# A two-layer decoder block on 8 cores: six weight subtractions on GpSimd instead of VectorE, context products in steps of one pair, context rows requested first

## The chip, the cores and the metric

The program runs on the 8 cores of one Trainium2 chip. Every core does the same work on 4 of the 32 batches and needs nothing from the others. A core has five engines, each with an instruction stream of its own that runs strictly in order: TensorE (PE, matrix products and transposes), VectorE (DVE), ScalarE (ACT), GpSimd (POOL) and SyncE (SP, which here only asks for transfers). They wait for each other by semaphores. The metric is the device time of the slowest core in microseconds.

## The reference

What is computed, on x of 32 x 64 x 512 and a context of the same shape:

```python
x = x + _L0_xattn_ref(_layernorm(x), ctx, ctx, Wq, Wk, Wv, Wo, bo, g)   # linear attention, 8 heads of 64
x = x + _L0_ffn_ref(_layernorm(x), A, B, Wr, br)                        # 8 low-rank experts, routed
x = x + _L1_xattn_ref(_layernorm(x), ctx, Wq, Wk, Wv, Wo, qw, kw)       # softmax attention, 32 heads, 8 key/value groups
x = x + _L1_ffn_ref(_layernorm(x), w_q, scales)                         # quantised weights
```

In the third line the keys and values come from the context and from the normalised latents: `kv = concatenate([context, latents])`, `k = rms_norm(kv @ Wk)`, `v = kv @ Wv`. The part of it on the context rows, `context @ Wk` and `context @ Wv`, needs nothing of the first two lines.

## The kernel before

A core's 4 batches are two **pairs** (p = 0, 1) of 128 rows each. The program has two long stages. In the first, up to about 108 us, the linear attention and the routed experts of both pairs are worked off on chains of short steps, and between their steps TensorE works off the context's keys and values of all 8 **groups** of the third line's attention. In the second stage the 16 steps (group, pair) of that attention follow, and then the last line.

The order on each engine is written out by hand: `PE_ORDER`, `ACT_ORDER`, `POOL_ORDER` and `DVE_ORDER` are lists of step names with their indices, and `in_order` calls the step functions in that order. A step waits for the semaphores that it needs; whatever stands behind it on its engine waits too.

Large products are made in three parts: each float32 operand is split into a high part (rounded to the short form that the array takes at full speed) and a low part (what is left), and `three_products` adds high x high, high x low and low x high. ScalarE makes the high part, VectorE or GpSimd the low part by a subtraction. For the context's products of groups 2 to 7 these are the steps `weights:g`: on ScalarE line 792 writes `kv_high` (128 x 1024), on VectorE line 1222 subtracts it from `raw_kv` and writes `kv_low`. `context_project:g` on TensorE (line 541) waits for that low part through the semaphore `ckv_low`. Groups 0 and 1 are multiplied unsplit (line 566). `context_evacuate:g` (ScalarE), `context_root:g` (GpSimd), `context_values:g` and `context_scale:g` (VectorE) and `context_keys:g` (TensorE and ScalarE) bring the result into place.

GpSimd has, in the first stage, these steps: `normalise_q` (line 1000, the softmax of the first line's queries), `kq_low` (line 1034, low parts of the latents' weights, 128 x 768), `context_root`, and the roots of the norms: `inverse_norm:p` (line 1007) for the first line's output, `y_root:p` and `z_root:p` (lines 221 to 224) for the two layer norms.

For pair 1 the chain of short steps is: `sum_squares:1` (TensorE, line 488), `bound_sum:1` (VectorE, 1162), `inverse_norm:1` (GpSimd, 1007), `widen:1` (ScalarE, 812), `widen_norm:1` (TensorE, 496), `first_residual:1` (VectorE, 1172 to 1178), `y_root:1` (GpSimd), `normalise_y:1` (ScalarE), `transpose_y:1` (TensorE, 504), and so on to the experts.

At the start SyncE asks for the input rows of pair 0 (`xres`, line 320), then its context rows (`cn`, line 323), then the rest; ScalarE's queue asks for `l_wk` and `l_wq`. VectorE begins with `layer_stats:0` and `normalise:0` on the input rows (lines 1089 to 1096), then `max_k:0.0` (line 1121) on the product of the context rows.

Of the kernel before, what the change touches and what calls it, by code (L numbers as in the profile page):

```python
# [10 lines left out]
ALU = mybir.AluOpType  # L11
# [43 lines left out]
    context_project:0 project_q:0.2 project_k:0.2 transpose_k:0.1.0 transpose_k:0.1.1 context:0.0 context_keys:0  # L55
    transpose_q:0.0.0 transpose_q:0.0.1 project_q:0.3 context_project:1 project_k:0.3 transpose_k:0.2.0
    transpose_k:0.2.1 context:0.1 transpose_q:0.1.0 transpose_q:0.1.1 project_q:1.0 project_k:1.0 context_keys:1
    transpose_k:0.3.0 transpose_k:0.3.1 context:0.2 context:0.3 project_q:1.1 project_k:1.1 transpose_q:0.2.0
    transpose_q:0.2.1 mix:0 transpose_k:1.0.0 transpose_k:1.0.1 project_q:1.2 transpose_q:0.3.0 transpose_q:0.3.1
    project_k:1.2 output:0 project_k:1.3 project_q:1.3 transpose_k:1.1.0 transpose_k:1.1.1 context_project:2  # L60
    sum_squares:0 transpose_q:1.0.0 transpose_q:1.0.1 context:1.0 context:1.1 context_keys:2 transpose_k:1.2.0
    transpose_k:1.2.1 widen_norm:0 context_project:3 transpose_q:1.1.0 transpose_q:1.1.1 context_project:4
    context_keys:3 transpose_k:1.3.0 transpose_k:1.3.1 transpose_y:0 context:1.2 context:1.3 transpose_q:1.2.0
    router_and_low:0 transpose_q:1.2.1 transpose_q:1.3.0 mix:1 transpose_q:1.3.1 transpose_low:0 output:1
    ffn_output:0 sum_squares:1 context_project:5 widen_norm:1 transpose_z:0 context_keys:4 context_project:6
    transpose_y:1 context_keys:5 router_and_low:1 queries:0 transpose_low:1 ffn_output:1 context_project:7
    keys_values:0 context_keys:6 transpose_z:1 transpose_queries:0 transpose_keys:0 keys_values:1 queries:1
    context_keys:7 scores:0 transpose_keys:1 keys_values:2 queries:2 transpose_queries:1 keys_values:3
    transpose_probs:0 transpose_keys:2 scores:1 queries:3 transpose_queries:2 attend:0 transpose_probs:1 scores:2
    transpose_queries:3 transpose_keys:3 keys_values:4 attend:1 queries:4 output_project:0 keys_values:5 scores:3  # L70
    transpose_probs:2 transpose_keys:4 queries:5 transpose_queries:4 output_project:1 attend:2 keys_values:6
    transpose_probs:3 transpose_keys:5 queries:6 transpose_queries:5 scores:4 keys_values:7 transpose_keys:6
    output_project:2 attend:3 queries:7 scores:5 transpose_queries:6 transpose_probs:4 transpose_keys:7
    keys_values:8 output_project:3 scores:6 transpose_queries:7 transpose_probs:5 attend:4 queries:8 keys_values:9
    output_project:4 attend:5 transpose_keys:8 scores:7 queries:9 transpose_queries:8 keys_values:10
    transpose_probs:6 output_project:5 scores:8 queries:10 transpose_queries:9 transpose_probs:7 transpose_keys:9
    attend:6 transpose_keys:10 keys_values:11 scores:9 queries:11 transpose_queries:10 keys_values:12
    transpose_probs:8 transpose_keys:11 attend:7 output_project:6 scores:10 transpose_queries:11 queries:12
    output_project:7 attend:8 transpose_probs:9 keys_values:13 transpose_keys:12 scores:11 transpose_queries:12
    queries:13 transpose_probs:10 output_project:8 transpose_keys:13 attend:9 keys_values:14 scores:12  # L80
# [47 lines left out]
    kq_low:0.0 normalise_q:0.3 normalise_q:1.0 kq_low:0.1 context_root:2 inverse_norm:0 normalise_q:1.1  # L128
    context_root:3 y_root:0 normalise_q:1.2 normalise_q:1.3 kq_low:0.2 kq_low:0.3 inverse_norm:1 z_root:0
    context_root:4 context_root:5 y_root:1 kq_low:1.0 z_root:1 context_root:6 context_root:7 query_root:0  # L130
    key_root:0 kq_low:1.1 kq_low:1.2 key_root:1 kq_low:1.3 query_root:1 key_root:2 kq_low:2.0 normalise_probs:0
    query_root:2 kq_low:2.1 kq_low:2.2 normalise_probs:1 query_root:3 key_root:3 kq_low:2.3 kq_low:3.0
    normalise_probs:2 key_root:4 query_root:4 kq_low:3.1 key_root:5 kq_low:3.2 kq_low:3.3 query_root:5
    normalise_probs:3 kq_low:4.0 key_root:6 query_root:6 key_root:7 kq_low:4.1 normalise_probs:4 kq_low:4.2
    kq_low:4.3 query_root:7 key_root:8 normalise_probs:5 kq_low:5.0 kq_low:5.1 kq_low:5.2 query_root:8 key_root:9
    normalise_probs:6 kq_low:5.3 query_root:9 key_root:10 normalise_probs:7 kq_low:6.0 kq_low:6.1 query_root:10
    key_root:11 normalise_probs:8 kq_low:6.2 kq_low:6.3 query_root:11 normalise_probs:9 key_root:12 query_root:12
    normalise_probs:10 key_root:13 kq_low:7.0 normalise_probs:11 kq_low:7.1 query_root:13 key_root:14 kq_low:7.2
    kq_low:7.3 key_root:15 query_root:14 normalise_probs:12 normalise_probs:13 query_root:15 normalise_probs:14
    normalise_probs:15 f1_low:0 f1_low:1 f1_low:2 f1_low:3 u_root:0 u_root:1  # L140
# [6 lines left out]
    weights:2 reciprocal_q:0.3 max_q:1.1 subtract_q:1.1 max_k:1.1 scale_mix:0 sum_q:1.0 max_q:1.2 max_k:1.2  # L147
    subtract_q:1.2 all_ones reciprocal_q:1.0 context_low max_k:1.3 max_q:1.3 sum_q:1.1 sum_q:1.2 bound_sum:0
    context_values:2 context_scale:2 reciprocal_q:1.1 reciprocal_q:1.2 weights:3 subtract_q:1.3 weights:4
    first_residual:0 context_values:3 context_scale:3 reciprocal_k:1 sum_q:1.3 reciprocal_q:1.3 router_logits:0  # L150
    scale_low:0 scale_mix:1 weights:5 context_values:4 weights:6 bound_sum:1 second_residual:0 first_residual:1
    context_scale:4 context_values:5 context_scale:5 z_low:0 weights:7 router_logits:1 scale_low:1
    second_residual:1 context_values:6 sum_queries:0 context_values:7 context_scale:6 values_low:0 wo_low:0.0
    scale_queries:0 scale_keys:0 z_low:1 context_scale:7 values_low:1 scale_keys:1 sum_queries:1 max_scores:0
    wo_low:0.1 scale_queries:1 wo_low:0.2 wo_low:0.3 values_low:2 reciprocal_probs:0 scale_keys:2 sum_queries:2
# [1431 lines left out]
```

## Time and profile before

| what | value |
|---|---|
| median of 3 runs | 295.75 us (279.75 to 296.12) |
| the profiled execution | 278.12 us |
| its span on the slowest core (core 7) | 275.9 us; all cores 274.4 to 275.9 |
| busy: TensorE, weight loads, VectorE, ScalarE, GpSimd | 256.1, 211.1, 182.9, 187.7, 153.2 us |
| TensorE's mean granted clock | 0.993 (0.993 to 0.994 on the cores) |
| DMA | 31.03 MB, mean 112 GB/s |

The span runs from the first to the last instruction of a core. "Busy" of TensorE includes pipelined time. The granted clock is a share of 2.4 GHz: 1.00 is 2.4 GHz, 0.50 is 1.2 GHz. A row of the time line has the start, the length, the engine, the line of the kernel and the operation, what it writes and reads, and in brackets how long the engine had been idle before and whose signal ended that. A row of the chain of waits has start, length and the work that the end was waiting for at that time. A row of the busy times by stretch has the stretch, its length, then busy time and number of instructions of TensorE, its weight loads, VectorE, ScalarE and GpSimd, then the granted clock, the share of the DMA engines and the GB/s that they moved.

### The profile page before, as it was taken

Reading aid. Unit: us, or ns where it says so; the run is one execution under the profiler, and the core shown is the slowest. Engines: PE = TensorE matmul, PEld = TensorE weight load, DVE = VectorE, ACT = ScalarE, POOL = GpSimd, SP = SyncE. Lnnn points to the kernel's source line nnn. Section 1 sums busy time; section 2 is a strip of 40 time slices with the busy share of each in tenths; the row PEclk is TensorE's granted clock in tenths of the full one; section 3 lists DMA queues with packets and bytes.
Section 4 is the critical chain, followed back from the end, with each engine's and each line's share of the span. In section 5 each row is a group of like instructions: output and inputs, shape, how many; then the busy total and the mean of one; then the engine's idle time right before and its main releaser. Section 6 shows DMA issues by size and latency. Waiting matters only on the chain.

```text
span 275.9 us, 5107 instructions; the slowest of 8 cores (274.4 to 275.9 us)
## 1 busy us (share of the span) xinstructions
PE 256.1 (93%) x1716; PEld 211.1 (77%) x1716; DVE 182.9 (66%) x333; ACT 187.7 (68%) x503; POOL 153.2 (56%) x180
## 2 busy tenths in 40 slices
PE   5699999999986996988999999999999999999795
PEld 5366766599845875877888898888988898888573
DVE  0699999879247446456767754854865586776854
ACT  2276999998654578389788679758755958566500
POOL 1106541665808059688899588847863773423631
PEclk9999999999999998999999999999999999999999
DMA  4999600000000830563455433281207222482002
GB/s 130 274 295 327 234 2 1 2 0 2 2 0 2 245 138 0 151 229 118 138 151 208 151 117 114 71 245 68 80 1 207 101 76 76 102 280 77 5 0 76
DMA packets 9530, 31.03 MB, mean 112 GB/s; under 512 B 1568, under 2 KB 1824, under 8 KB 9504
## 3 DMA queue, kind: packets, MB, share of 16 engines
q1 hardware_dynamic: 9216, 30.17, 35.0%
q10 hardware_dynamic: 288, 0.52, 0.8%
q8 instruction: 14, 0.23, 0.3%
q14 instruction: 12, 0.10, 0.1%
HBM read 30.17 MB, written 0.52 MB: 111 GB/s over the span
## 4 chain that ended last, share of the span: by engine, by line
PE 83%; DVE 4%; POOL 4%; ACT 3%; DMA 3%; issue 2%; SPq 0%; ACTq 0%; POOLq 0%
PE op L1379 5%; PE op L1380 5%; PE op L1381 5%; PE tqp L1379 5%; PE tqp L1381 5%; PE tqp L1380 5%; PE kp L636 5%; PE kp L407 3%; PE qp L1379 3%; PE gmp L442 3%; PE qp L1381 3%; PE qp L1380 3%; PE op L476 3%; PE gmp L1379 3%; PE op L566 3%; PE qp L396 3%
## 5 line engine op out<-in xcount | busy, mean ns | idle before, releaser
L1034 POOL TENSOR_TENSOR l_wkq<-raw_kq,l_wkq 128x768 fp32r<-128x768 f32 x32 | 59.2, 1866 | 15.6 <-ACT l_wkq L887 15.6
L887 ACT ACTIVATE l_wkq<-raw_kq 128x768 fp32r<-128x768 f32 x32 | 26.2, 845 | 2.3 <-DMA raw_kq<-in_l_w 2.0
L1059 POOL TENSOR_TENSOR p_norm<-p_exp,prec 128x512 f32<-128x512 f32 x16 | 17.8, 1113 | 17.6 <-DVE prec L1293 16.5
L1379 PE MATMUL op<-l_wkq,latent_t 128*128 128x512 f32 x64 | 26.5, 414 | 0.9 <-issue 0.9
L1379 PE MATMUL tqp<-l_wo,oT 128*128 128x512 f32 x64 | 25.9, 405 | 1.1 <-issue 0.9
L1380 PE MATMUL op<-l_wkq,latent_t 128*128 128x512 f32 x64 | 25.4, 397 | 0.0
L1381 PE MATMUL op<-l_wkq,latent_t 128*128 128x512 f32 x64 | 25.2, 394 | 0.0
L1381 PE MATMUL tqp<-l_wo,oT 128*128 128x512 f32 x64 | 25.2, 393 | 0.0
L1380 PE MATMUL tqp<-l_wo,oT 128*128 128x512 f32 x64 | 25.1, 392 | 0.0
L1000 POOL TENSOR_TENSOR qn<-qn,qrec 128x1024 f32<-128x1024 f32 x8 | 16.8, 2106 | 13.2 <-DVE qrec L1140 13.2
L942 ACT ACTIVATE p_exp<-kp,bias 128x128 f32<-128x128 f32 x64 | 22.7, 375 | 0.2
L1271 DVE TENSOR_REDUCE q_ss<-q_sq 128x4 f32<-128x512 f32 x16 | 10.9, 684 | 15.0 <-ACT q_sq L915 14.9
L1379 PE MATMUL gmp<-l_wkq,latent_t 128*128 128x256 f32 x64 | 19.2, 301 | 0.5 <-DVE ks L1265 0.4
L1381 PE MATMUL gmp<-l_wkq,latent_t 128*128 128x256 f32 x64 | 18.4, 288 | 0.0
L1380 PE MATMUL gmp<-l_wkq,latent_t 128*128 128x256 f32 x64 | 18.4, 288 | 0.0
L915 ACT ACTIVATE q_sq<-op 128x512 f32<-128x512 f32 x16 | 9.6, 601 | 12.1 <-PE op L1381 12.1
L1041 POOL TENSOR_TENSOR q_r<-q_ms,consts 128x4 f32<-128x4 f32 x16 | 17.0, 1065 | 1.3
L957 ACT ACTIVATE oT<-qp 128x512 fp32r<-128x512 f32 x16 | 9.6, 598 | 10.9 <-PE qp L1381 9.2
L770 ACT ACTIVATE kexp<-kp,knmax 128x512 f32<-128x512 f32 x16 | 10.9, 696 | 8.0 <-DVE knmax L1121 8.0
L1306 DVE TENSOR_TENSOR oT<-qp,oT 128x512 fp32r<-128x512 f32 x16 | 11.0, 688 | 7.6 <-ACT oT L957 7.5
L1313 DVE TENSOR_TENSOR xres<-tqp,xres 128x512 f32<-128x512 f32 x16 | 11.0, 686 | 6.1 <-PE tqp L1381 6.0
L1379 PEld LDWEIGHTS tqp<-l_wo,oT 128*128 128x128 f32 x64 | 12.0, 188 | 3.9 <-issue 1.2
(257 smaller groups left out, 793.9 us busy)
## 6 DMA issues: line engine op xcount, KB each, us to landing
raw_kq<-in_l_w SPq DMA_DIRECT2D x16, 768.0 KB, 6.8
raw_kv<-in_l_w SPq DMA_DIRECT2D x8, 512.0 KB, 12.9
obuf<-in_l_w SPq DMA_DIRECT2D x8, 512.0 KB, 4.1
raw_wo<-in_l_w SPq DMA_DIRECT2D x8, 512.0 KB, 4.8
raw_kq<-in_f_wq SPq DMA_DIRECT2D x3, 256.0 KB, 5.9
raw_kq<-in_f_sc SPq DMA_DIRECT2D x3, 256.0 KB, 7.7
xres<-in_x SPq DMA_DIRECT2D x2, 256.0 KB, 6.2
cn<-in_ctx SPq DMA_DIRECT2D x2, 256.0 KB, 7.7
```

What stands on the lines that cost most here:

```text
L636: mm = nc.tensor.matmul(sp_[:, at:at + P], qT[:, b, half * P:(half + 1) * P], keys(i, b), start=True, stop=True)
L887: nc.scalar.activation(kq(group, 0, q * KQ_PIECE, KQ_PIECE), raw_piece(raw_kq, q, KQ_PIECE), ACT.Copy).then_inc(S["kq_high"], 1)
L942: last = nc.scalar.activation(pe_[:, a, :], sp_[:, a * P:(a + 1) * P], ACT.Exp, bias=bias[:, a:a + 1], accum_out=psum_[:, a:a + 1])
L1000: nc.gpsimd.tensor_tensor(heads(qn[:, :, j, :]), heads(qn[:, :, j, :]), spread(qrec[:, p, :, j, :], L0_DH), ALU.mult).then_inc(S["q_norm"], 1)
L1034: nc.gpsimd.tensor_tensor(kq(group, 1, q * KQ_PIECE, KQ_PIECE), raw_piece(raw_kq, q, KQ_PIECE), plain(kq(group, 0, q * KQ_PIECE, KQ_PIECE) ...
L1041: return nc.gpsimd.tensor_tensor(root[:], mean[:], consts[:, 0:n], ALU.pow)
L1059: nc.gpsimd.tensor_tensor(pn[:], pe_[:], spread(prec[:], P), ALU.mult).then_inc(S["p_normed"], 1)
L1306: nc.vector.tensor_tensor(by_batch(oT[:, 1, :, :]), by_head(op), plain(by_batch(oT[:, 0, :, :])), ALU.subtract).then_inc(S["o_split"], 1)
L1313: nc.vector.tensor_tensor(at, yp, at, ALU.add).then_inc(S["y_added"], 1)
L1379: nc.tensor.matmul(out, stationary[0], moving[0], start=first, stop=False)
L1380: nc.tensor.matmul(out, stationary[0], moving[1], start=False, stop=False)
L1381: return nc.tensor.matmul(out, stationary[1], moving[0], start=False, stop=last)
```

## The change

Three edits. The low parts of the context's K and V weights (`weights:2` to `weights:7`) are subtracted by GpSimd instead of VectorE, at places that `POOL_ORDER` names. `context_project` takes a group and a pair, and its two pairs stand next to each other in `PE_ORDER`; the semaphore `ckv_done` counts pairs, and all who wait for it wait for twice the number. SyncE asks for pair 0's context rows before its input rows.

```diff
 POOL_ORDER = """
...
+    kq_low:0.0 weights:2 normalise_q:0.3 normalise_q:1.0 kq_low:0.1 context_root:2 inverse_norm:0 weights:3
+    normalise_q:1.1 weights:4 context_root:3 y_root:0 normalise_q:1.2 normalise_q:1.3 kq_low:0.2 kq_low:0.3
+    inverse_norm:1 weights:5 weights:6 z_root:0 context_root:4 context_root:5 y_root:1 weights:7 kq_low:1.0
...
+            load_c(0)
             load_x(0)
-            load_c(0)
...
-            def context_project(group):
+            def context_project(group, p):
 
-                if group == 0:
+                if group == 0 and p == 0:
                     pe.wait_ge(S["wvo_ready"], 1)
...
-                for p in range(HP):
-                    if group == 0:
-                        pe.wait_ge(S[f"ct_in{p}"], 16)
-                    for c in range(HC):
...
+                if group == 0:
+                    pe.wait_ge(S[f"ct_in{p}"], 16)
+                for c in range(HC):
...
                 mm.then_inc(S["ckv_done"], 1)
...
-                act.wait_ge(S["ckv_done"], group + 1)
+                act.wait_ge(S["ckv_done"], HP * (group + 1))
...
+            def weights(group):
+
+                pool.wait_ge(S["ckv_high"], group - WHOLE_GROUPS + 1)
+                nc.gpsimd.tensor_tensor(split_kv(group, 1)[:], raw_kv[group][:], plain(split_kv(group, 0)[:]),
+                                        ALU.subtract).then_inc(S["ckv_low"], 1)
...
-            def weights(group):
-
-                dve.wait_ge(S["ckv_high"], group - WHOLE_GROUPS + 1)
-                nc.vector.tensor_tensor(split_kv(group, 1)[:], raw_kv[group][:], plain(split_kv(group, 0)[:]),
-                                        ALU.subtract).then_inc(S["ckv_low"], 1)
```

How the orders stand. GpSimd before, from `kq_low:0.2` and `kq_low:0.3` (l_wkq) over `inverse_norm:1` (rnorm) to `z_root:0` (zr) and the first of `context_root:4`; in brackets are the semaphores that an instruction waits for:

```order
L1034 TENSOR_TENSOR l_wkq<-raw_kq,l_wkq 128x768 [waits kq_high] x2
L1007 TENSOR_TENSOR rnorm<-ssum,consts 128x8 [waits rwide_ready,ssum_ready]
L221 TENSOR_TENSOR zr<-zmom,consts 128x1 [waits zstats_ready]
L222 TENSOR_TENSOR zr<-zr,consts 128x1 [waits pool_chain]
L223 TENSOR_TENSOR zr<-zmom,zr 128x1 [waits pool_chain]
L224 TENSOR_TENSOR zr<-zr,consts 128x1 [waits pool_chain]
L1025 TENSOR_TENSOR context_ms<-context_ss,consts 128x2 [waits ck_summed]
```

The same place of GpSimd now:

```order
L1041 TENSOR_TENSOR l_wkq<-raw_kq,l_wkq 128x768 [waits kq_high] x2
L1008 TENSOR_TENSOR rnorm<-ssum,consts 128x8 [waits rwide_ready,ssum_ready]
L1035 TENSOR_TENSOR kv_low<-raw_kv,kv_high 128x1024 [waits ckv_high] x2
L223 TENSOR_TENSOR zr<-zmom,consts 128x1 [waits zstats_ready]
L224 TENSOR_TENSOR zr<-zr,consts 128x1 [waits pool_chain]
L225 TENSOR_TENSOR zr<-zmom,zr 128x1 [waits pool_chain]
L226 TENSOR_TENSOR zr<-zr,consts 128x1 [waits pool_chain]
```

Two subtractions, `weights:5` and `weights:6`, now stand between `inverse_norm:1` and `z_root:0`.

TensorE now, at the same time of the program: the end of `output:1` (op), `ffn_output:0` (kp), `sum_squares:1` (tqp) and the first products of `context_project:5` (qp):

```order
L478 MATMUL op<-qT,mT 64x512 x7
L527 MATMUL kp<-ffn_out,lowT 128x512 [waits lt_copied]
L490 MATMUL tqp<-same_batch,sq 128x2 [waits qt_copied,sq_done]
L490 MATMUL tqp<-same_batch,sq 128x2 x3
L1379 MATMUL qp<-kv_high,kv_low 128x256 [waits ckv_low]
L1380 MATMUL qp<-kv_low 128x256
L1381 MATMUL qp<-kv_high,kv_low 128x256
```

TensorE's order is the one of before here; what signals `ckv_low` is GpSimd and no longer VectorE.

SyncE's first requests now (before, the first two stood the other way round):

```order
L325 DMA cn<-in_ctx 128x512
L322 DMA xres<-in_x 128x512
L343 DMA qT<-in_l_wv 128x256
L343 DMA qT<-in_l_wo 128x256
L328 DMA cT<-in_ctx_t 128x512
```

The context rows of pair 0 have changed places with its input rows; nothing else of SyncE's order has moved.

## Rows read from the trace of the kernel before

**Rows 1.** Busy times by stretch, core 7.

```profile
16.30:62.00 45.70, 45.67 (x359) 31.63 (x358) 41.56 (x57) 40.43 (x89) 20.89 (x17) 1.00 0.34 114
...
68.50:82.40 13.90, 12.85 (x131) 8.89 (x129) 5.56 (x12) 9.13 (x22) 6.64 (x4) 1.00 0.01 1
82.40:98.00 15.60, 12.36 (x86) 10.61 (x85) 8.32 (x20) 7.95 (x22) 5.88 (x13) 1.00 0.48 143
...
108.00:255.00 147.00, 144.83 (x887) 127.95 (x887) 95.03 (x183) 106.56 (x322) 98.92 (x103) 0.99 0.42 130
```

**Rows 2.** Time line of all engines, start to 13 us.

```profile
6.95 0.69 DVE L1089 BATCH_NORM_STATS2 stats<-xres 128x6 f32<-128x512 f32 x1
...
8.81 0.55 DVE L1096 TENSOR_SCALAR xn<-xres,moments,rstd 128x512 f32<-128x512 f32 x1 [0.95 <-POOL rstd L994]
...
9.62 1.13 PE L407 MATMUL kp<-cn,l_wk 64*128 64x512 f32 x4 [1.76 <-DMA cn<-in_ctx]
...
10.79 1.23 DVE L1121 TENSOR_REDUCE knmax<-kp 128x2 f32<-128x1024 f32 x1 [1.44 <-PE kp L407]
```

**Rows 3.** Chain of waits, 16 to 30 us: context_project:0 and context_project:1.

```profile
16.61 3.46 PE op L566 x16
...
26.44 3.65 PE op L566 x16
```

**Rows 4.** Instructions of one line: lengths in ns (least, median, most), starts, shape.

```profile
L1222 DVE TENSOR_TENSOR kv_low<-raw_kv,kv_high x6: 1160/1219/1569, 38.9 to 91.8; 128x1024 fp32r<-128x1024 f32 x6
...
L1034 POOL TENSOR_TENSOR l_wkq<-raw_kq,l_wkq x9: 1814/1847/1933, 36.6 to 118.6; 128x768 fp32r<-128x768 f32 x9
...
L1069 POOL TENSOR_TENSOR l_wkq<-obuf,l_wkq x1: 1271/1271/1271, 262.0 to 262.0; 128x512 fp32r<-128x512 f32 x1
...
L1000 POOL TENSOR_TENSOR qn<-qn,qrec x8: 1901/1903/2750, 21.8 to 69.7; 128x1024 f32<-128x1024 f32 x8
```

**Rows 5.** Time line of all engines, 58 to 66 us.

```profile
58.39 1.64 POOL L1007 TENSOR_TENSOR rnorm<-ssum,consts 128x8 f32<-128x8 f32 x1
...
59.76 1.16 DVE L1222 TENSOR_TENSOR kv_low<-raw_kv,kv_high 128x1024 fp32r<-128x1024 f32 x1
...
60.00 2.68 POOL L1000 TENSOR_TENSOR qn<-qn,qrec 128x1024 f32<-128x1024 f32 x1
...
64.77 0.69 DVE L1174 TENSOR_TENSOR xres<-xres,obuf 128x512 f32<-128x512 f32 x1
```

**Rows 6.** Chain of waits, 52 to 116 us.

```profile
61.57 0.44 PE kp L496 x4
...
65.70 0.12 PE qp L1379
...
82.48 0.23 PE qp L1379
...
85.41 0.45 PE tqp L496 x4
85.89 0.76 DVE obuf L1172
```

**Rows 7.** Time line of GpSimd, 82 to 100 us.

```profile
82.77 1.64 POOL L1007 TENSOR_TENSOR rnorm<-ssum,consts 128x8 f32<-128x8 f32 x1 [7.63 <-DVE ssum L1162]
...
99.45 1.86 POOL L1034 TENSOR_TENSOR l_wkq<-raw_kq,l_wkq 128x768 fp32r<-128x768 f32 x1 [9.71 <-ACT l_wkq L887]
```

**Rows 8.** Time line of VectorE, 75 to 83 us.

```profile
75.71 1.21 DVE L1222 TENSOR_TENSOR kv_low<-raw_kv,kv_high 128x1024 fp32r<-128x1024 f32 x1
...
82.52 0.17 DVE L1162 TENSOR_SCALAR ssum<-tqp 128x8 f32<-128x8 f32 x1 [2.65 <-PE tqp L488]
```

**Rows 9.** Busy times by stretch: core 0 from 82, core 4 from 104.

```profile
82.00:98.00 16.00, 12.75 (x81) 11.39 (x81) 8.14 (x19) 7.49 (x21) 5.90 (x13) 0.89 0.52 155
...
104.00:107.00 3.00, 1.26 (x8) 0.82 (x9) 2.90 (x8) 2.75 (x7) 2.84 (x6) 1.00 0.00 0
107.00:112.00 5.00, 4.89 (x23) 4.32 (x23) 1.54 (x5) 3.68 (x10) 4.17 (x5) 0.66 0.51 152
```

More of the change, by code:

```diff
@@ L54 @@
     project_k:0.0 project_q:0.0 value_output project_k:0.1 project_q:0.1 transpose_k:0.0.0 transpose_k:0.0.1
[L55 to L68, printed above, removed]
@@ new lines @@
+    transpose_q:0.1.1 project_q:1.0 project_k:1.0 context_keys:1 transpose_k:0.3.0 transpose_k:0.3.1 context:0.2
+    context:0.3 project_q:1.1 project_k:1.1 transpose_q:0.2.0 transpose_q:0.2.1 mix:0 transpose_k:1.0.0
+    transpose_k:1.0.1 project_q:1.2 transpose_q:0.3.0 transpose_q:0.3.1 project_k:1.2 output:0 project_k:1.3
+    project_q:1.3 transpose_k:1.1.0 transpose_k:1.1.1 context_project:2.0 context_project:2.1 sum_squares:0
+    transpose_q:1.0.0 transpose_q:1.0.1 context:1.0 context:1.1 context_keys:2 transpose_k:1.2.0 transpose_k:1.2.1
@@ new lines @@
+    widen_norm:0 context_project:3.0 context_project:3.1 transpose_q:1.1.0 transpose_q:1.1.1 context_project:4.0
+    context_project:4.1 context_keys:3 transpose_k:1.3.0 transpose_k:1.3.1 transpose_y:0 context:1.2 context:1.3
+    transpose_q:1.2.0 router_and_low:0 transpose_q:1.2.1 transpose_q:1.3.0 mix:1 transpose_q:1.3.1 transpose_low:0
+    output:1 ffn_output:0 sum_squares:1 context_project:5.0 context_project:5.1 widen_norm:1 transpose_z:0
+    context_keys:4 context_project:6.0 context_project:6.1 transpose_y:1 context_keys:5 router_and_low:1 queries:0
@@ L127 @@
     layer_rstd:0 context_root:0 normalise_q:0.0 normalise_q:0.1 normalise_q:0.2 context_root:1 layer_rstd:1
[L128 to L136, printed above, removed]
@@ new lines @@
+    normalise_q:1.1 weights:4 context_root:3 y_root:0 normalise_q:1.2 normalise_q:1.3 kq_low:0.2 kq_low:0.3
+    inverse_norm:1 weights:5 weights:6 z_root:0 context_root:4 context_root:5 y_root:1 weights:7 kq_low:1.0
+    z_root:1 context_root:6 context_root:7 query_root:0 key_root:0 kq_low:1.1 kq_low:1.2 key_root:1 kq_low:1.3
+    query_root:1 key_root:2 kq_low:2.0 normalise_probs:0 query_root:2 kq_low:2.1 kq_low:2.2 normalise_probs:1
+    query_root:3 key_root:3 kq_low:2.3 kq_low:3.0 normalise_probs:2 key_root:4 query_root:4 kq_low:3.1 key_root:5
@@ L141 @@
+    kq_low:7.1 query_root:13 key_root:14 kq_low:7.2 kq_low:7.3 key_root:15 query_root:14 normalise_probs:12
+    normalise_probs:13 query_root:15 normalise_probs:14 normalise_probs:15 f1_low:0 f1_low:1 f1_low:2 f1_low:3
+    u_root:0 u_root:1
 """
@@ L146 @@
     context_values:1 normalise:1 sum_q:0.3 context_scale:1 max_q:1.0 max_k:1.0 subtract_q:1.0 reciprocal_k:0
[L147 to L155, printed above, removed]
@@ L176 @@
-    probs_low:14 reciprocal_probs:15 add_output:13 attended_low:14 f1_weight:0 f1_weight:1 f1_weight:2 f1_weight:3
-    probs_low:15 add_output:14 attended_low:15 u_low:0 add_output:15 u_stats:0 u_stats:1 u_low:1 shift:0 shift:1
-    last_residual:0 last_residual:1
+    reciprocal_q:0.3 max_q:1.1 subtract_q:1.1 max_k:1.1 scale_mix:0 sum_q:1.0 max_q:1.2 max_k:1.2 subtract_q:1.2
+    all_ones reciprocal_q:1.0 context_low max_k:1.3 max_q:1.3 sum_q:1.1 sum_q:1.2 bound_sum:0 context_values:2
+    context_scale:2 reciprocal_q:1.1 reciprocal_q:1.2 subtract_q:1.3 first_residual:0 context_values:3
@@ new lines @@
+    context_scale:3 reciprocal_k:1 sum_q:1.3 reciprocal_q:1.3 router_logits:0 scale_low:0 scale_mix:1
+    context_values:4 bound_sum:1 second_residual:0 first_residual:1 context_scale:4 context_values:5
+    context_scale:5 z_low:0 router_logits:1 scale_low:1 second_residual:1 context_values:6 sum_queries:0
+    context_values:7 context_scale:6 values_low:0 wo_low:0.0 scale_queries:0 scale_keys:0 z_low:1 context_scale:7
+    values_low:1 scale_keys:1 sum_queries:1 max_scores:0 wo_low:0.1 scale_queries:1 wo_low:0.2 wo_low:0.3
@@ L1074, in _ @@
                 "inverse_norm": inverse_norm, "y_root": y_root, "z_root": z_root, "context_root": context_root,
-                "kq_low": kq_low, "key_root": key_root, "query_root": query_root,
+                "weights": weights, "kq_low": kq_low, "key_root": key_root, "query_root": query_root,
                 "normalise_probs": normalise_probs, "u_root": u_root, "f1_low": f1_low}
```

125 lines of the change are left out of this document (67 added, 58 removed).

## The prediction

> **What bounds the kernel now.** I read the busy time by stretch first. From 16.30 to 62.00 us TensorE is busy for 45.67 of 45.70 us, and from 108 to 255 us for 144.83 of 147.00: there it is the bound, and whatever delays it is not won back. Between 68.50 and 98 us it loses time: 1.05 us in the first stretch, 3.24 us in the second [rows 1]. The chain of waits says why: from 81 us on it alternates between TensorE and the short steps of pair 1's residual: context_project:5 runs from 82.48 to 85.41, widen_norm:1 begins the moment it ends, and VectorE's first_residual:1 follows at 85.89 [rows 6]. So context_project:5 now fills, for nothing, the time in which GpSimd makes the root that widen_norm:1 needs anyway. The change touches just that place. No weights step of VectorE (kv_low, line 1222) stands in the chain.
>
> The sum is made against the profiled execution: its span is 275.9 us and its time 278.12, so 2.2 us lie around the span. The runs shown have the median 295.75; the profiled execution is 17.6 below it and 1.6 below the lowest run, 279.75. I forecast the time of an execution like these two.
>
> **Start: context rows first.** VectorE's order still begins with layer_stats:0 and normalise:0, and only then comes max_k:0.0. Before, the input rows were there at 6.95, the normalised rows were written at 8.81 + 0.55 = 9.36, 2.41 us later; the context rows came at 9.62, and max_k:0.0 began at 10.79, behind the product [rows 2]. Changing the two requests changes the landings: context rows at about 7, input rows at about 9.5. The context product is then early, but max_k:0.0 stands behind normalise:0, which ends at 9.5 + 2.41 = 11.9. So max_k:0.0 goes from 10.79 to about 11.95: **+1.15 us**. The exponentials of the keys and the next products hang on it, and from 16.30 TensorE has no slack to win it back [rows 1]. Bounds: 0, if both transfers land together, and 2, if the input rows come a little later than the context rows did.
>
> **Context products, one step per pair.** The two steps of a group stand next to each other everywhere, and each consumer now waits for twice the count, so nothing is handed over earlier. What is added is a second, already fulfilled wait and one more signal for each of 8 groups. Group 0 had a wait for each pair already and took 3.46 us, group 1 without it 3.65 [rows 3]: **0**, bounds 0 and 0.8 (a tenth of a microsecond for each).
>
> **Six subtractions move to GpSimd.** On VectorE one took 1.16 to 1.57 us; as none was on the chain, their leaving saves nothing by itself. On GpSimd the nearest rows are the same subtraction on 768 columns, median 1.847 us, on 512 columns 1.271 us, and normalise_q, 1024 columns with a repeated second input, 1.90 to 2.75 [rows 4]. Through 512 and 768 one gets 1.847 + (1.847 - 1.271) = 2.42, in proportion to 768 2.46. I take **2.45 us**, with the ends 1.9 and 2.75. The GPSIMD Engine Reference of the Trainium skill (Performance versus the Vector engine) gives 4497 ns for such a two-input operation on 2048 columns, so an estimate of 2.25 us for 1024, and advises VectorE for it; that would make the wait of the last part 4.2 instead of 4.4.
>
> What waits for each, in GpSimd's order:
>
> weights:2 runs behind kq_low:0.0 and pushes normalise_q:0.3 by some 0.6 us; its transpose comes later than that, and context_project:2 is far off: 0.
>
> weights:3 stands behind inverse_norm:0, which ends at 58.39 + 1.64 = 60.03 [rows 5], so it ends at 62.45. TensorE wants it at 61.57 + 0.44 = 62.01 [rows 6]: +0.45. Then normalise_q:1.1 (1.90) ends at 64.35 and weights:4 at 66.8, where TensorE, now 0.45 late, wants it at 65.70 + 0.45 = 66.15: +0.65 more. With the small change of pace at the first product behind a wait (0.23 instead of 0.12) that is 1.2. It can be worse: where normalise_q:1.1 and VectorE's subtraction ran together, GpSimd took 2.68 instead of 1.90 and VectorE 1.57 instead of 1.16 [rows 4, 5]; they had both inputs in the same memory. Now VectorE's addition of 0.69 at 64.77 [rows 5] comes up to 1.6 us earlier, as weights:4 no longer stands ahead of it, and falls on this stretch: +0.7. The Trainium skill, SBUF — State Buffer (Who interferes with whom), says that a VectorE instruction with two inputs there and a GpSimd one that reads there shut each other out; these rows agree with it. I take **+1.5 us** for the pair of waits, with the ends 0 (at 1.9 us each) and 2.3.
>
> weights:5 is the large one. In the new order it stands behind inverse_norm:1, although it could have been made long before: VectorE made it at 75.71 [rows 8], and GpSimd idles for 7.63 us ahead of inverse_norm:1 [rows 7]. inverse_norm:1 needs VectorE's bound_sum:1, which needs TensorE's sum_squares:1; and directly behind sum_squares:1 TensorE wants context_project:5. So TensorE stands still through the whole round: bound_sum at 82.52 [rows 8], inverse_norm from 82.77 to 82.77 + 1.64 = 84.41 [rows 7], weights:5 to 84.41 + 2.45 = 86.86, so 86.9 instead of 82.48: 4.4 us. Its 2.93 us come after that, no longer in the cover of inverse_norm, and widen_norm:1 moves from 85.41 to 89.8. Everything behind hangs on it: first_residual:1, y_root:1, transpose_y:1. weights:6 and z_root:0 follow on GpSimd, but the residual of pair 1 comes later than they do, so the rest moves by the same 4.4 and not by more. **+4.4 us**, ends 3.8 and 4.8. weights:7 goes behind y_root:1 into an idle time of GpSimd of 9.71 us [rows 7]: 0.
>
> **Clock.** Each core already has one stretch at half clock behind a stretch in which TensorE had little to do. On core 4 it had 1.26 us of work between 104 and 107, and from 107 to 112 the granted clock is 0.66: that is (1 - 0.66) x 5 x 2 = 3.4 us at 1.2 GHz. On core 0 the same falls between 82 and 98, at 0.89, so 3.5 us [rows 9]. The clock is 2.4 GHz elsewhere. Now TensorE stands still for 4.4 us in one piece, longer than in either place, so the clock will fall there on every core, and context_project:5 runs its first 3.4 us at half pace, which costs 1.7 us less what widen_norm:1 can hide (nothing). It may take the place of the stretch that the core has now (net 0), or come on top (+1.7; two more, +3). The slowest of eight cores counts: **+1.5 us**.
>
> **Sum:** 278.12 + 1.15 + 0 + 1.5 + 4.4 + 1.5 = **286.7 us**, 3% slower. About 2% (5.6 us) is what a measurement of this kernel can tell from no change.
>
> **Rivals.** (1) *Only the one wait counts.* The start is hidden, as both transfers land together; weights:3 and weights:4 take 1.9 us, as normalise_q does alone; the clock's fall replaces the old one. Then 278.1 + 4.4 = 282.5, up to 283.6, still within 2%. For it: normalise_q's 1.90 is a row of that very size; against: the rows with the same operation scale to 2.45. Chance 0.15. (2) *Not slower.* VectorE loses 6 x 1.2 = 7.2 us of work [rows 4], and first_residual:0 comes up to 1.6 us earlier; were the chain there on VectorE, and weights:5 ready before sum_squares:1 ends, it would be 278.1 - 1.6 = 276.5. The point from which it decides is 82.48: weights:5 has to end before it, which needs GpSimd to run ahead of inverse_norm:1, and its order forbids that. Chance 0.04, half of it for over 2%. (3) *The clock falls twice and the shared memory path costs more*: 278.1 + 1.15 + 2.3 + 4.8 + 3 = 289.4. Chance 0.13. (4) *The change doesn't do what it says*: if the context rows were not earlier at all, only the 1.15 is gone; 285.5, inside the forecast's own range.
>
> **How the numbers follow.** The forecast itself (283.7 to 288.5) has 0.68. Slower by over 2%: 0.68 + 0.13 = 0.81; within 2%: 0.15 + 0.02 = 0.17; faster by over 2%: 0.02. The range goes from rival 1's 282.5 to 290, which takes in rival 3 and leaves out rival 2 and part of rival 1.
>
> **What would show it.** In the profile after: max_k:0.0 on VectorE near 11.9; kv_low on GpSimd at 2.4 to 2.5 us; TensorE's first product of context_project:5 behind 4 us of idle time whose releaser is GpSimd's kv_low; short waits of the same kind ahead of context_project:3 and :4; granted clock 0.5 for some 3 us behind the long one; from the attention's start on, the same rows as before, 7 to 9 us later. If GpSimd's subtraction takes under 2 us, or the chain at 82 us goes on without a wait, the forecast is wrong.

## The result, and the profile after

The changed kernel takes 290.67 us (median of 4 runs, 290.28 to 290.99); against before the ratio is 1.0389, 95% interval 1.0334 to 1.0445: 3.9% slower. Ratios, and the medians of the experiments, leave out executions in which some cores ran at a lower clock through much of the program, whatever the kernel; before's 295.75 and 296.12 were of that kind, and a row that is taken from such an execution is of a core that kept its clock. By the ratio before takes 290.67 / 1.0389 = 279.8 us. The forecast was 286.7 with a range to 290.0. The sign held, and four of the five terms came within 0.3 us of their size. The term for the clock did not.

Both profiled executions can be laid side by side on their slowest cores, core 7 before and core 3 after, by where TensorE (or VectorE, for max_k:0.0) begins a step in the time line:

| stretch | before us | after us | difference | forecast |
|---|---|---|---|---|
| start of the span to max_k:0.0 | 10.79 | 12.18 | +1.39 | +1.15 |
| to sum_squares:0 | 45.76 | 46.87 | +1.11 | 0 |
| to transpose_y:0 (context_project:3 and :4) | 12.91 | 14.61 | +1.70 | +1.5 |
| to sum_squares:1 | 11.97 | 11.97 | 0 | 0 |
| to widen_norm:1 (context_project:5) | 3.82 | 10.46 | +6.64 | +4.4 and the clock |
| to transpose_y:1 (context_project:6) | 7.43 | 10.00 | +2.57 | the clock |
| to ffn_output:1 | 5.76 | 5.77 | +0.01 | 0 |
| to scores:0 (context_project:7) | 15.76 | 15.01 | -0.75 | the clock |
| to the end of the span | 161.70 | 161.73 | +0.03 | 0 |
| sum | 275.90 | 288.60 | +12.70 | +8.55 |

From the attention's start (scores:0) on nothing differs: the whole loss is in the first 127 us. The rows that carry it follow, each to be laid beside its group of before.

The start, beside [rows 2]: the time line of core 3. VectorE's row with an idle time of 7.14 us is where the input rows land.

```profile
8.38 1.13 PE L409 MATMUL kp<-cn,l_wk 64*128 64x512 f32 x4
...
9.86 0.06 DVE L1095 MEMSET spare<- 128x1 f32 x1 [7.14 <-DMA xres<-in_x]
9.86 0.69 DVE L1096 BATCH_NORM_STATS2 stats<-xres 128x6 f32<-128x512 f32 x1
...
11.72 0.55 DVE L1103 TENSOR_SCALAR xn<-xres,moments,rstd 128x512 f32<-128x512 f32 x1 [0.95 <-POOL rstd L995]
12.18 1.22 DVE L1128 TENSOR_REDUCE knmax<-kp 128x2 f32<-128x1024 f32 x1
12.41 1.13 PE L398 MATMUL qp<-l_wq,xn 64*128 64x512 f32 x4 [2.90 <-DVE xn L1103]
```

The landings changed places as forecast, and max_k:0.0 stands behind the normalised rows. The last row is what the forecast did not look at: TensorE idles 2.90 us ahead of the queries' product, and its clock falls. Busy times by stretch, core 3 (columns as in [rows 1]):

```profile
8.00:12.50 4.50, 1.60 (x11) 0.68 (x10) 1.65 (x6) 0.00 (x0) 0.75 (x2) 1.00 1.01 337
12.50:17.00 4.50, 4.49 (x42) 2.50 (x44) 3.35 (x3) 2.89 (x7) 0.00 (x0) 0.66 0.97 310
```

On cores 3 and 6 the clock is 0.83 and 0.81 between 8 and 17 us, on the other six 1.00; before it was 1.00 on all eight. Some 0.85 of the +1.11 of the second stretch is that: the six cores at 1.00 take 45.80 to 46.04 us for it, core 3 takes 46.87. The other 0.26 the cores at 1.00 show too (median 46.02 us, against 45.76 on core 7 before); it fits the late queries' product.

The subtractions, beside [rows 4]: all of line 1035 on core 3 (least, median, most in ns).

```profile
L1035 POOL TENSOR_TENSOR kv_low<-raw_kv,kv_high x6: 2340/2368/2818, 40.9 to 103.0; 128x1024 fp32r<-128x1024 f32 x6
```

The two short waits, beside [rows 5] and the first rows of [rows 6]: GpSimd, TensorE and VectorE of core 3 between 60 and 71 us.

```profile
60.89 1.64 POOL L1008 TENSOR_TENSOR rnorm<-ssum,consts 128x8 f32<-128x8 f32 x1
62.50 2.37 POOL L1035 TENSOR_TENSOR kv_low<-raw_kv,kv_high 128x1024 fp32r<-128x1024 f32 x1
64.82 1.90 POOL L1001 TENSOR_TENSOR qn<-qn,qrec 128x1024 f32<-128x1024 f32 x1
66.68 2.82 POOL L1035 TENSOR_TENSOR kv_low<-raw_kv,kv_high 128x1024 fp32r<-128x1024 f32 x1
...
65.01 0.36 PE L1379 MATMUL op<-kv_high,kv_low 128*128 128x256 f32 x1 [0.50 <-POOL kv_low L1035]
69.65 0.36 PE L1379 MATMUL qp<-kv_high,kv_low 128*128 128x256 f32 x1 [0.70 <-POOL kv_low L1035]
...
65.41 1.87 DVE L1181 TENSOR_TENSOR xres<-xres,obuf 128x512 f32<-128x512 f32 x1
```

The idle times, 0.50 and 0.70, are near the forecast's 0.45 and 0.65. Counted from start to start the two waits cost 0.75 and 0.95 us, the 1.70 of the table: context_project:3 begins 1.10 us behind widen_norm:0 where it was 0.35, and context_project:4 begins 1.74 us behind the transposes ahead of it where it was 0.79. VectorE's addition, 0.69 us in [rows 5], now takes 1.87: it began while GpSimd ran normalise_q. weights:4 began while that addition ran, and takes 2.82 instead of 2.37. Before, normalise_q began behind a subtraction of VectorE and took 2.68 [rows 5]. In all three it is the one that began later that got longer. That agrees with the Trainium skill, SBUF — State Buffer (Who interferes with whom), which calls the path that the two engines share an exclusive lock.

The long wait, beside [rows 7] and the last rows of [rows 6]: GpSimd and TensorE of core 3, 84 to 104 us.

```profile
86.96 1.64 POOL L1008 TENSOR_TENSOR rnorm<-ssum,consts 128x8 f32<-128x8 f32 x1 [7.93 <-DVE ssum L1169]
88.57 4.67 POOL L1035 TENSOR_TENSOR kv_low<-raw_kv,kv_high 128x1024 fp32r<-128x1024 f32 x2
...
85.63 1.05 PE L490 MATMUL tqp<-same_batch,sq 128*128 128x2 f32 x8 [0.38 <-ACT sq L806]
90.96 0.58 PE L1379 MATMUL qp<-kv_high,kv_low 128*128 128x256 f32 x1 [4.28 <-POOL kv_low L1035]
...
96.09 0.60 PE L498 MATMUL tqp<-ident,wide 128*128 128x128 f32 x4
```

GpSimd is idle for 7.93 us, makes the root, and only then weights:5 (the row of 4.67 us is weights:5 and weights:6 together); TensorE waits 4.28 us. What comes behind the wait is in the chain of waits of the same core: the start of context_project:5, its end, and context_project:6.

```profile
90.96 0.58 PE qp L1379
91.54 0.21 PE qp L1380
...
96.25 0.45 PE tqp L498 x4
96.73 0.76 DVE obuf L1179
...
100.80 0.58 PE qp L1379
101.39 0.21 PE qp L1380
...
106.27 0.45 PE tqp L506 x4
```

All but the last products of context_project:5 take 0.21 us where they took 0.12, so it lasts 96.25 - 90.96 = 5.29 us instead of 2.93 [rows 6], and context_project:6 runs wholly at that pace too, 106.27 - 100.80 = 5.47. The granted clock by stretch says the same (core 3, then core 7; beside [rows 9], and the first row beside the third of [rows 1], where TensorE was busy for 12.36 us at 1.00):

```profile
82.40:98.00 15.60, 9.63 (x48) 7.15 (x44) 3.23 (x8) 4.03 (x11) 9.10 (x11) 0.78 0.00 1
...
92.00:98.00 6.00, 4.69 (x25) 4.45 (x24) 1.24 (x2) 1.68 (x7) 4.07 (x9) 0.68 0.00 0
98.00:104.00 6.00, 4.54 (x21) 3.91 (x22) 3.38 (x9) 3.02 (x5) 2.16 (x5) 0.61 0.44 140
...
116.00:122.00 6.00, 3.78 (x23) 2.97 (x22) 4.61 (x11) 4.76 (x15) 5.69 (x10) 0.81 0.00 0
```

```profile
98.00:104.00 6.00, 5.77 (x27) 5.77 (x28) 1.18 (x3) 2.32 (x4) 2.57 (x2) 0.50 0.97 349
...
116.00:122.00 6.00, 4.54 (x24) 4.10 (x25) 3.58 (x9) 4.80 (x10) 5.84 (x5) 0.72 0.13 16
```

In the profiled execution of before each core had one such stretch, near 90 or near 108 us. After, seven cores have three: at context_project:5, at context_project:6 and near 118 us. Core 6 has only the first of them (1.00 in 98:104 and in 116:122), and with 284.2 us it is the fastest core.

So the 12.70 us are 1.39 + 0.26 + 1.70 + 4.28 = 7.6 us of waits and order, where 7.05 were forecast, and 0.85 + (6.64 - 4.28) + 2.57 - 0.75 = 5.0 us of clock, where 1.5 were.

### The profile page after: what moved, and what is told of

Its sections match the earlier page's. It is cut to its first block, busy times and chain, and to the rows that moved or that the text cites. A ratio compares the mean times of both kernels' runs of the same rounds, so it can differ in the third digit from the quotient of the medians.

```text
span 288.6 us, 5114 instructions; the slowest of 8 cores (284.2 to 288.6 us)
## 1 busy us (share of the span) xinstructions
PE 263.3 (91%) x1716; PEld 217.1 (75%) x1716; DVE 176.9 (61%) x327; ACT 188.0 (65%) x503; POOL 166.4 (58%) x186
## 4 chain that ended last, share of the span: by engine, by line
PE 75%; POOL 10%; DVE 5%; issue 4%; ACT 3%; DMA 2%; SPq 0%; POOLq 0%; DVEq 0%; ACTq 0%
PE tqp L1379 5%; PE tqp L1381 5%; PE tqp L1380 5%; PE op L1379 5%; PE op L1381 4%; PE op L1380 4%; PE kp L637 4%; PE qp L1379 3%; PE qp L1381 3%; PE qp L1380 3%; PE kp L409 3%; PE qp L398 3%; POOL kv_low L1035 3%; DMA xres<-in_x 2%; PE op L567 2%
## 5 line engine op out<-in xcount | busy, mean ns | idle before, releaser
L1001 POOL TENSOR_TENSOR qn<-qn,qrec 128x1024 f32<-128x1024 f32 x8 | 16.0, 2008 | 10.9 <-DVE qrec L1147 10.9
L771 ACT ACTIVATE kexp<-kp,knmax 128x512 f32<-128x512 f32 x16 | 10.9, 696 | 10.1 <-DVE knmax L1128 10.1
L916 ACT ACTIVATE q_sq<-op 128x512 f32<-128x512 f32 x16 | 9.6, 600 | 11.9 <-PE op L1381 11.9
L1379 PE MATMUL qp<-kv_high,kv_low 128*128 128x256 f32 x32 | 12.0, 374 | 5.5 <-POOL kv_low L1035 5.0
L1035 POOL TENSOR_TENSOR kv_low<-raw_kv,kv_high 128x1024 fp32r<-128x1024 f32 x6 | 14.6, 2438 | 2.4 <-ACT kv_high L793 2.4
```

The lines of the kernel that those rows point to most:

```text
L1001: nc.gpsimd.tensor_tensor(heads(qn[:, :, j, :]), heads(qn[:, :, j, :]), spread(qrec[:, p, :, j, :], L0_DH), ALU.mult).then_inc(S["q_norm"], 1)
L1035: nc.gpsimd.tensor_tensor(split_kv(group, 1)[:], raw_kv[group][:], plain(split_kv(group, 0)[:]), ALU.subtract).then_inc(S["ckv_low"], 1)
L1379: nc.tensor.matmul(out, stationary[0], moving[0], start=first, stop=False)
```

## The experiments

Theory A: the order of GpSimd makes TensorE stand still, and standing still costs a second time, because the clock falls behind it and the next places with little work then keep it down. Its rivals are named in the expectations. 11 kernels ran, in three sets, each beside runs of before; the changed kernel itself was in none of them, so a difference from its 290.67 us is good to a microsecond or two.

**weights:5 and weights:6 earlier.** In the changed kernel's `POOL_ORDER`:

```diff
-    inverse_norm:1 weights:5 weights:6 z_root:0
+    weights:5 weights:6 inverse_norm:1 z_root:0
```

> The changed kernel with one edit in GpSimd's order: weights:5 and weights:6 stand ahead of inverse_norm:1 instead of behind it, so six subtractions stay on GpSimd. Theory A (the wait of TensorE at context_project:5 and the half clock behind it cost most): the 4.3 us of idle time go and with them most of the half clock, so 8 us less than the changed kernel, 282 to 283 us; widen_norm:1 follows sum_squares:1 by 3.8 us as before the change. Rival B (GpSimd's added 14 us of work cost the time, wherever they stand): no gain over the changed kernel, 289 to 291 us.

Measured: 282.31 us, ratio to before 1.0069 (1.0035 to 1.0103). GpSimd and TensorE of core 3:

```profile
76.06 2.37 POOL L1035 TENSOR_TENSOR kv_low<-raw_kv,kv_high 128x1024 fp32r<-128x1024 f32 x1
79.95 2.35 POOL L1035 TENSOR_TENSOR kv_low<-raw_kv,kv_high 128x1024 fp32r<-128x1024 f32 x1 [1.52 <-ACT kv_high L793]
84.03 1.64 POOL L1008 TENSOR_TENSOR rnorm<-ssum,consts 128x8 f32<-128x8 f32 x1 [1.73 <-DVE ssum L1169]
```

```profile
82.69 1.05 PE L490 MATMUL tqp<-same_batch,sq 128*128 128x2 f32 x8 [0.38 <-ACT sq L806]
83.61 0.36 PE L1379 MATMUL qp<-kv_high,kv_low 128*128 128x256 f32 x1
```

The same two subtractions at the same price now lie in GpSimd's idle time, TensorE goes on without a wait, and sum_squares:1 to widen_norm:1 is 3.83 us again. Some 8 of the 11 us (290.67 - 282.31 = 8.4) hung on two names in a list; the subtractions' length and GpSimd's load don't explain them.

**The subtractions back on VectorE**, with the swap of the requests and the steps of one pair kept:

```diff
+            def weights(group):
+                dve.wait_ge(S["ckv_high"], group - WHOLE_GROUPS + 1)
+                nc.vector.tensor_tensor(split_kv(group, 1)[:], raw_kv[group][:], plain(split_kv(group, 0)[:]),
+                                        ALU.subtract).then_inc(S["ckv_low"], 1)
```

> The changed kernel with the six subtractions back on VectorE, at the places of the kernel before; the steps of one pair and the context rows first stay. Theory A: only the start is left, 1 to 2 us over the kernel before, 280 to 281 us, and max_k:0.0 begins about 1.3 us later than in the kernel before (median of the cores). Rival C (the start costs most, because input rows land late and the clock falls there): 284 us or more.

Measured: 282.02 us, ratio 1.0042 (1.0017 to 1.0068). max_k:0.0 begins at 10.15 to 12.10 us on the eight cores, against 9.44 to 10.79 before. Rival C, 284 or more, falls.

**The steps of one pair alone**, in the kernel before.

> The kernel before with only the context products in steps of one pair. All theories: no difference that can be measured, 279 to 280 us; at most 0.8 us more if the second wait of each group costs a tenth of a microsecond.

Measured: 279.54 us, ratio 0.9956 (0.9915 to 0.9997): no cost, as forecast. Nothing in this kernel was expected to be faster, so ratios within half a per cent of 1 are not read as effects here; the 1.0042 above is one of them.

**TensorE kept busy through the wait.** The changed kernel; behind sum_squares:1 TensorE makes five products that nobody reads:

```diff
+            def keep_warm(n):
+                pe.wait_ge(S["k_exp"], 2 * HC * HP)
+                pe.wait_ge(S["sq_done"], HP)
+                for _ in range(n):
+                    nc.tensor.matmul(kp[1], same_batch[:], sq[:], start=True, stop=True)
...
-    ffn_output:0 sum_squares:1 context_project:5.0
+    ffn_output:0 sum_squares:1 keep_warm:5 context_project:5.0
```

> The changed kernel with five products added on TensorE, directly behind sum_squares:1 and ahead of context_project:5, into a PSUM bank that nobody reads; they take about 4.3 us, the length of the wait for weights:5. Nothing else moves. Theory A: the wait stays, but the clock stays at 2.4 GHz through context_project:5, which takes 2.9 instead of 5.1 us, and perhaps behind it too: 2 to 4 us less than the changed kernel, 286.5 to 288.5 us. Rival D (the half clock costs nothing, as only the wait counts): 290 to 291 us, no gain.

Measured: 287.34 us, ratio 1.0219 (1.0173 to 1.0265). TensorE of core 7 (each of the five products is two instructions):

```profile
85.55 1.05 PE L497 MATMUL tqp<-same_batch,sq 128*128 128x2 f32 x8 [0.39 <-ACT sq L813]
86.46 4.54 PE L487 MATMUL kp<-sq,same_batch 128*128 128x512 f32 x10
90.89 0.38 PE L1386 MATMUL qp<-kv_high,kv_low 128*128 128x256 f32 x1
91.11 0.28 PE L1387 MATMUL qp<-kv_low 128*128 128x256 f32 x1
```

context_project:5 begins as late as without them, but 2.97 us later it is done (90.89 to 93.86; 2.93 to 2.97 us on all eight cores), and sum_squares:1 to widen_norm:1 takes 8.3 us instead of 10.5. Adding work made the kernel 290.67 - 287.34 = 3.3 us faster (4.8 by the two ratios): that much of the loss was the clock behind this one wait.

**The wait alone**, in the kernel before: context_project:5 also waits for a signal that GpSimd gives some 4.3 us later.

```diff
+                if group == 5:
+                    pe.wait_ge(S["ck_root"], 5)
```

> The kernel before with one wait added and nothing else: context_project:5 on TensorE also waits for the fifth signal of context_root, which GpSimd gave in the trace of before at 86.7 us. No subtraction moves, no request moves. Theory A (standing still is itself what costs the clock): TensorE idles some 4.3 us ahead of context_project:5, and its 24 products and more behind them run at half clock, so from sum_squares:1 to widen_norm:1 it takes about 10.3 us instead of 3.82, later stretches at half clock come on top, and the total is 280.7 + 4.3 + 3.3 = 288 us. Rival E (the clock falls only because the start and the two short waits ahead of it already cost it something, or because GpSimd's work disturbs): 280.7 + 4.3 = 285 us, with context_project:5 in 2.93 us.

Measured: ratio 1.0298 (1.0215 to 1.0381), median 288.11 us. TensorE of core 3, and its busy time by stretch:

```profile
80.34 1.05 PE L488 MATMUL tqp<-same_batch,sq 128*128 128x2 f32 x8 [0.39 <-ACT sq L807]
85.62 0.58 PE L1381 MATMUL qp<-kv_high,kv_low 128*128 128x256 f32 x1 [4.22 <-POOL context_r L1030]
...
90.91 0.74 PE L496 MATMUL tqp<-ident,wide 128*128 128x128 f32 x4
```

```profile
86.00:92.00 6.00, 5.64 (x28) 5.41 (x27) 0.32 (x1) 0.83 (x5) 0.15 (x1) 0.57 0.00 0
92.00:98.00 6.00, 3.58 (x16) 2.95 (x17) 4.46 (x11) 3.87 (x7) 1.86 (x6) 0.72 0.45 149
98.00:104.00 6.00, 5.53 (x33) 5.20 (x32) 1.30 (x3) 0.60 (x1) 0.00 (x0) 0.72 0.83 287
...
116.00:122.00 6.00, 6.00 (x24) 5.47 (x24) 1.87 (x6) 3.69 (x10) 5.01 (x5) 0.51 0.42 131
```

With nothing moved to GpSimd, 4.22 us of standing still make the same rows as the change: 5.29 us for context_project:5, and half clock there, at context_project:6 (95.7 to 101.0 us) and near 118 us. Before takes 280.5 us in the runs beside it, so the price of the wait is 288.1 - 280.5 = 7.6 us, 3.4 more than its length; by the interval of the ratio it is 6.0 to 10.7. This is the run that decides for theory A.

That price is the slowest core's. On core 4 of the same execution the wait is as long (4.24 us), but the clock is back before context_project:5 ends, and stays:

```profile
92.00:98.00 6.00, 3.79 (x28) 3.32 (x29) 4.68 (x11) 3.76 (x7) 1.83 (x5) 1.00 0.50 155
98.00:104.00 6.00, 5.18 (x31) 4.08 (x29) 1.49 (x5) 2.94 (x12) 0.00 (x0) 1.00 0.86 282
```

From sum_squares:1 to scores:0 it takes 118.24 - 80.76 = 37.5 us, and core 3 takes 123.59 - 80.34 = 43.3; before, every core takes 32.7 to 32.8. So the same wait costs 4.7 us on one core, where its stretch takes the place of the old one, and 10.5 on another, where the later stretches follow. What decides between the two is not shown; of eight cores some pay in full, and the slowest counts.

**All three places filled** in the changed kernel: keep_warm:5 behind sum_squares:1, keep_warm:2 behind widen_norm:1, keep_warm:1 behind keys_values:0.

> The changed kernel with products added whose result nobody reads, at three places: five behind sum_squares:1, as in the run that had only these, two behind widen_norm:1 and one behind keys_values:0. The long wait for the low part stays. Theory A: 287.4 us, as with the five alone, less what is left of half clock behind widen_norm:1, 0 to 1.5 us: 286 to 287.4, granted clock 0.995 or more on most cores. If the added products cost more than the clock gives back, 288. Rival D (the clock is not what is missing from the sum): no better than 290.

Measured: 285.55 and 285.72 us in the two executions that count, too few for a ratio, and a little under the 286 that was expected. That is 290.67 - 285.6 = 5.0 us below the changed kernel. That the table puts 5.0 us down to the clock as well is in part chance: the added products fill the stretch that before has too, and in the profiled execution cores 0, 3 and 4 still have 0.986 to 0.987 over the span.

**weights:5 and :6 early and the old requests**: of the change, the subtractions on GpSimd and the steps of one pair are left.

> The changed kernel with weights:5 and weights:6 ahead of inverse_norm:1 and with the requests in the old order; the subtractions stay on GpSimd. Theory A: of the four terms only the waits at context_project:3 and :4 are left, 1.7 us: 282.3 us if they count in full, 281 if the slowest core had slack for part of them; the start is back at a median of 10.1 us for max_k:0.0. Rival B (GpSimd's load counts through the rest of the program): 284 us or more. Rival F (VectorE's lighter load gives something back): 280 us or less.

Measured: 281.83 us, ratio 1.0065 (1.0033 to 1.0096): 1.8 us, which fits the 1.7 of the two short waits. VectorE's lighter load gave nothing back that can be seen.

**The swap alone**, in the kernel before.

> The kernel before with one edit: the context rows of pair 0 are requested ahead of its input rows. Theory A (the start term as forecast): max_k:0.0 at a median of about 11.2 us over the cores instead of 10.1, the total about 1 us above before, 281.9. Rival H (the start is hidden, and what the runs with the swap lost was the steps of one pair): the same time as before, 280.8, although the landings change places.

Measured: 282.17 us, ratio 1.0092 (1.0054 to 1.0129), some 2.6 us where about 1 was expected. max_k:0.0 begins at 9.90 to 12.60 us; on core 1, the latest, TensorE idles 3.45 us ahead of the queries' product and the clock is 0.82 from 8 to 17 us.

**The swap, and max_k:0.0 ahead of normalise:0:**

```diff
-    layer_stats:0 normalise:0 max_k:0.0 max_q:0.0
+    layer_stats:0 max_k:0.0 normalise:0 max_q:0.0
```

> As the run with the swap alone, and max_k:0.0 now stands between layer_stats:0 and normalise:0 in VectorE's order, so that it no longer waits for the normalised rows. Theory A (the place behind normalise:0 is what costs): max_k:0.0 about 0.8 us earlier than with the swap alone, near 10.3 us, and the total back at 280.8 to 281.2. Rival I (the queries' products, which then come later by the 1.2 us of max_k, take over): 282 or more, although max_k:0.0 is early.

Measured: 282.25 us, ratio 1.0091 (1.0062 to 1.0120): rival I holds. Time line and busy times of core 2:

```profile
10.40 1.23 DVE L1121 TENSOR_REDUCE knmax<-kp 128x2 f32<-128x1024 f32 x1
...
11.55 0.54 DVE L1096 TENSOR_SCALAR xn<-xres,moments,rstd 128x512 f32<-128x512 f32 x1
...
12.23 2.08 PE L396 MATMUL qp<-l_wq,xn 64*128 64x512 f32 x4 [1.90 <-DVE xn L1096]
```

```profile
8.00:17.00 9.00, 6.81 (x54) 3.44 (x54) 5.17 (x9) 2.25 (x7) 0.75 (x2) 0.81 0.95 277
```

max_k:0.0 is at 10.40 again and sum_squares:0 still begins at 58.96 on this core, as late as after the whole change (59.05). On the five cores whose clock stayed at 1.00 it begins at 57.1 to 57.9 us, against 55.2 to 56.6 before. What the swap delays are the input rows, and the queries' product, which needs them, is enough to carry the loss with max_k out of the way.

**Added products in the kernel before.** Two behind widen_norm:1 and one behind keys_values:0; then two and two.

```diff
-    ffn_output:0 sum_squares:1 context_project:5 widen_norm:1 transpose_z:0 context_keys:4 context_project:6
+    ffn_output:0 sum_squares:1 context_project:5 widen_norm:1 keep_warm:2 transpose_z:0 context_keys:4 context_project:6
...
-    keys_values:0 context_keys:6
+    keys_values:0 keep_warm:1 context_keys:6
```

> The kernel before with three products added whose result nobody reads: two of 128 x 512 in full float32 behind widen_norm:1, one behind keys_values:0, at the two places where a core of before has its one stretch at half clock. The computation is otherwise unchanged. Theory A (half clock comes from places with little work on TensorE, and costs 0.8 to 1.6 us here): if the added work lies in idle time, the stretches go and the time falls to about 279.5 us; if each product pushes the chain by its own length of 0.9 us, 281 to 282. Rival G (the clock falls at these places whatever runs there): the granted clock stays at 0.993 and the time at 280.7 or more.

Measured: 277.61 us, ratio 0.9914 (0.9878 to 0.9949), below the 279.5 that was forecast. widen_norm:1 to transpose_y:1 takes 7.40 to 7.44 us on all eight cores, as before on the three cores whose clock stayed up there, so the two products cost nothing. From 88 to 94 us on core 2, before and then with the products:

```profile
88.00:94.00 6.00, 5.28 (x30) 5.04 (x30) 2.55 (x4) 2.98 (x5) 0.33 (x2) 0.72 0.96 349
```

```profile
88.00:94.00 6.00, 4.53 (x35) 3.89 (x34) 3.72 (x8) 3.21 (x5) 1.12 (x4) 1.00 0.62 174
```

The clock stays up there. Over the span it is 0.998 to 1.000 on five cores; cores 0, 4 and 7 keep a later stretch (0.992 to 0.993).

> The kernel before with added products whose result nobody reads, as in the run with two and one, but two behind widen_norm:1 and two behind keys_values:0. Theory A (every place with little work can be filled, the clock then stays up): the cores that still had one stretch at half clock near 108 us lose it, granted clock 0.998 to 1.000 everywhere, and the time is 277 to 277.8. Rival J (the fourth product lies on the path and costs its own 0.9 us): 278.5 to 279.

Measured: 276.53 to 276.74 us in the three executions that count, ratio 0.9895 (0.9828 to 0.9961), granted clock 0.998 to 1.000 on all eight cores in each of the three, as theory A has it. It is the fastest kernel of this study, though not shown to beat the one with three products, whose interval overlaps.

## Why the prediction was right and wrong

- **Start, +1.15.** Measured +1.39 on the slowest core (max_k:0.0 came at 12.18 where 11.9 was forecast), but the nearness is in part luck. The forecast let the loss go through max_k alone. The queries' product waits for the same rows, the clock fell at the start on two cores (0.85 us on core 3), and moving max_k out of the way gave nothing back. What the swap costs by itself is between 1.2 us (with the steps of one pair, ratio 1.0042) and 2.6 us (alone, 1.0092); laid on top of the earlier weights:5 it added nothing that can be seen (ratios 1.0069 and 1.0065). These runs don't settle it closer.
- **Steps of one pair, 0.** Right; 0.9956 alone.
- **A subtraction, 2.45 us.** 2.34 to 2.37 alone, 2.82 beside VectorE's addition; inside the bounds of 1.9 and 2.75 but for that one. The estimate of 2.25 us from the Trainium skill, GPSIMD Engine Reference (Performance versus the Vector engine), was 0.1 below the row.
- **weights:3 and :4, +1.5.** Measured +1.70, by the forecast's waits and its shared path.
- **weights:5, +4.4.** Measured 4.28, with the releaser forecast. Rival 2 (not slower) falls by the rule that it named: weights:5 could not end early in that order, and where the order allowed it, the loss was gone.
- **Clock, +1.5: the step that failed.** The prediction said that the first 3.4 us of context_project:5 would run at half pace, and that this would cost 1.7 us or replace the stretch that the core already has. That the clock falls there on every core held (context_project:5 takes 4.95 to 5.29 us on the eight). The size did not. Half pace lasted some 5.0 us, nearly all of context_project:5 (5.29 us for 2.93, +2.36), it came again at context_project:6 (+2.57), and on core 3 at the start (+0.85); against that stands only a shorter old stretch (-0.75). Together these are 5.0 us between the two profiled executions. The length of the half-clock stretch was copied from a place with 1.26 us of work in 3 us; behind a full stop it was longer, and on seven of eight cores it did not end the matter for the next sparse places. The Trainium skill, TensorE: Matmul & The Clock Gate (HAM oscillation — how this bites in real kernels), puts the penalty at half of the time spent at half clock; 2.36 us lost over some 5.0 agree. Rival 3 had +3 for the clock, and there it was nearer; its other half, dearer subtractions, did not happen.
- **The base.** The terms were added to 278.12 us. Before takes 279.8 by the ratio, and 279.7 to 280.5 in the medians of three later sets of its runs. In the profiled execution all of its cores have 0.993 or 0.994; in 38 of the 39 later ones that count at least one core has less than 0.99, so some core of before nearly always seems to pay for more than one stretch. The base was 1.7 us too low, and as a price of the change the 5.0 us of clock are as much too high: by the ratio the change costs 290.67 - 279.8 = 10.9 us, of which 7.6 are waits and order and 3.3 are clock. That is about what the five added products gave back, and still twice the term.
- **The rivals' sums.** Rival 1 took 1.9 us for weights:3 and :4 but left the long wait at 4.4; with 1.9 there too it would be 3.85, and its time 282.0. Rival 2 gave half of its chance to over 2% faster, although its own time, 276.5, is 0.6% faster.

## What to carry to other kernels

A wait of the matrix engine of some microseconds can cost more than its length: here 4.2 us of standing still cost 7.6 on the slowest of eight cores and 4.7 on another, so price it with the products behind it at half pace, and with the next sparse places as well. Before moving work to a slower engine, look in that engine's order for what the work will stand behind; here the same two instructions at the same length cost some 8 us or nothing that can be seen, by whether they stood behind or ahead of one root. Where such a wait can't go, a few products that nobody reads can be worth their place.

## What was not expected of the hardware

- Added work made both kernels faster: 290.67 to 285.6 us with eight products more, and before by 0.9 to 1.1% with three or four (under 2%, but with intervals that leave out 1).
- The clock can fall within the first 17 us: 2.90 us (core 3 after) and 3.45 us (core 1 with the swap alone) without work on TensorE were followed by 0.83 and 0.82 there. The length of the idle time alone doesn't decide: with the swap and max_k:0.0 first, 1.90 us were followed by 0.81 on cores 0 and 2 and by 1.00 on cores 1, 3, 4 and 7.
- Two-input instructions of VectorE and GpSimd on the same memory lengthen either one: 2.68 for 1.90 us on GpSimd before, 1.87 for 0.69 us on VectorE after; the one that began later got longer.
